# Graph layer with a row-normalised adjacency: late DMA transposes between the last loads, more filling matmuls, and a last chunk cut three to one

### What is the reference?

```python
def reference(x, adj, W):            # x 8x2048x128, adj 2048x2048, W 128x128, all float32
    h = relu(layernorm(x))           # over the 128 features, eps 1e-5
    A = relu((adj + adj.T) * 0.5)
    D = A.sum(axis=1)
    d = where(D > 0, D ** -0.5, 0)
    L = eye(2048) - d[:, None] * A * d[None, :]
    return x + relu(L @ (h @ W))     # for each of the 8 batches
```

### What does the change do?

The DMA transposes of rows 9 and 10 are issued between the loads of shells 12, 13 and 14, those of rows 11 to 15 after the loads of W and of batch 1. Shells 0 to 4 instead of 0 to 2 have their relu and halves done in two pieces. The filling matmuls are 40 at the start, then 12, 20, 6 and 6 (before 32, 6, 12, 6, 6 and 6), and the first-stage lists of all engines are in another order. In the steady batches the product of the previous chunk with W stands after ten row blocks instead of eight where j is 0, and the waits for `g` are put at row blocks 0 and 4. The last chunk is cut into three blocks and one, and the first piece's product with W stands after 12 row blocks of the second piece. Of the reordered lists of VectorE and ScalarE only the beginnings are shown.

```diff
@@ -42,10 +42,11 @@
     RING, DIAG, BANKS, QT, NSLOT = 79, 3, 4, 4, 4
     EARLY, DM = NB // 2, 9
     BY_DMA = [8, 8, 8, 8, 8, 8, 8]
-    SPLIT = 3
+    SPLIT = 5
+    TAIL_FROM = 12
     LN_GROUPS = [(0, 1), (1, 3), (4, 4), (8, 4), (12, 4)]
     HALF = NB // 2
-    HCW = CW // 2
+    END = [(0, BPC - 1), (BPC - 1, 1)]
     LAST = B * NCH - 1
     assert F == P and B % 2 == 0 and NB % BPC == 0
 
...
 
         PE_ORDER = (
-            "W32 T0.0 W6 T0.1 W12 T0.2 T0.3 T0.4 M0.0 W6 T1.0 W6 T1.1 W6 P0.0 T1.2 T1.3 P0.1 P0.2 C0 "
-            "M0.1 T2.0 P0.3 T2.1 T2.2 T2.3 C1 P1.0 P1.1 P1.2 P1.3 T3.0 T3.1 M1.0 T3.2 M1.1 T3.3 M2.0 C2 "
-            "T4.0 P2.0 P2.1 P2.2 T4.1 P2.3 T4.2 M2.1 M3.0 C3 T5.0 P3.0 T5.1 T5.2 M3.1 P3.1 P3.2 P3.3 "
-            "T6.0 C4 T6.1 T6.2 P4.0 P4.1 P4.2 M4.0 P4.3 C5 T7.0 T7.1 T7.2 P5.0 P5.1 P5.2 M5.0 P5.3 T8.0 "
-            "M6.0 T8.1 C6 P6.0 T9.0 P6.1 T9.1 P6.2 C7 P6.3 M7.0 T10.0 T10.1 T11.0 M8.0 C8 P7.0 P7.1 "
-            "P7.2 P7.3 T11.1 P8.0 P8.1 T12.0 P8.2 P8.3 C9 T13.0 M8.1 C10 P9.0 P9.1 M9.0 C11 M9.1 P9.2 "
-            "P9.3 T14.0 P10.0 M10.0 C12 P10.1 P10.2 C13 M10.1 P10.3 M11.0 P11.0 P11.1 M12.0 P11.2 C14 "
-            "P11.3 P12.0 P12.1 T15.0 M13.0 P12.2 P12.3 P13.0 P13.1 P13.2 P13.3 M14.0 P14.0 P14.1 P14.2 "
-            "P14.3 P15.0 P15.1 P15.2 P15.3 "
+            "W40 T0.0 T0.1 W12 T0.2 T0.3 T0.4 W20 M0.0 T1.0 W6 T1.1 W6 P0.0 P0.1 T1.2 P0.2 T1.3 P0.3 "
+            "M0.1 C0 T2.0 T2.1 M1.0 T2.2 C1 T2.3 T3.0 M1.1 T3.1 P1.0 P1.1 T3.2 T3.3 P1.2 M2.0 P1.3 M2.1 "
+            "C2 T4.0 T4.1 P2.0 P2.1 P2.2 T4.2 P2.3 C3 M3.0 T5.0 T5.1 M3.1 P3.0 P3.1 T5.2 P3.2 C4 T6.0 "
+            "T6.1 T6.2 P3.3 P4.0 P4.1 T7.0 M4.0 T7.1 P4.2 P4.3 M5.0 T7.2 C5 C6 P5.0 P5.1 P5.2 P5.3 T8.0 "
+            "T8.1 P6.0 P6.1 P6.2 M6.0 T9.0 T9.1 P6.3 C7 T10.0 P7.0 P7.1 P7.2 P7.3 T10.1 M7.0 C8 M8.0 C9 "
+            "T11.0 P8.0 T11.1 P8.1 P8.2 P8.3 T12.0 C10 T13.0 P9.0 P9.1 P9.2 M8.1 T14.0 M9.0 C11 P9.3 "
+            "M9.1 P10.0 C12 M10.0 T15.0 P10.1 C13 P10.2 M10.1 P10.3 M11.0 P11.0 C14 P11.1 P11.2 P11.3 "
+            "M12.0 P12.0 P12.1 P12.2 P12.3 M13.0 P13.0 P13.1 P13.2 P13.3 M14.0 P14.0 P14.1 P14.2 P14.3 "
+            "P15.0 P15.1 P15.2 P15.3 "
         ).split()
...
             for k in range(EARLY):
                 load_pieces(k)
-                if k % 2 == 0:
+                if k % 2 == 1:
                     load_x0(k // 2 + 1)
-            for k in range(EARLY, NB):
+            for k in range(EARLY, TAIL_FROM):
                 load_shell(k)
-                if k == NB - 2:
-                    sp.dma_start(w_sb[:, :], W).then_inc(w_here, 16)
+
+            def load_w():
+                sp.dma_start(w_sb[:, :], W).then_inc(w_here, 16)
 
             def load_x(b, par):
                 for h in range(2):
@@ -368,12 +370,19 @@
                     sp.wait_ge(adjT_ready, t_before[col + 1])
                 load_x(1, 1)
 
-            for j in range(DM, NB):
-                if j == DM + 2:
-                    load_x1()
-                mirror_late_row(j)
-            if DM + 2 >= NB:
-                load_x1()
+            load_shell(12)
+            mirror_late_row(9)
+            load_shell(13)
+            mirror_late_row(10)
+            load_shell(14)
+            load_shell(15)
+            load_w()
+            load_x1()
+            mirror_late_row(11)
+            mirror_late_row(12)
+            mirror_late_row(13)
+            mirror_late_row(14)
+            mirror_late_row(15)
 
             def store(b, j, par):
                 sp.wait_ge(add_done, NCH * b + j + 1)
@@ -390,10 +399,10 @@
                         store(b, j, j % 2)
             for j in range(NCH - 1):
                 store(B - 1, j, j % 2)
-            for h in range(2):
+            for h, (t, n) in enumerate(END):
                 sp.wait_ge(last_add_done, h + 1)
-                t = (NCH - 1) * BPC + 2 * h
-                sp.dma_start(out_blocks[B - 1, :, t:t + 2, :], o_sb[:, 1, 2 * h:2 * h + 2]).then_inc(stored[1], 16)
+                u = (NCH - 1) * BPC + t
+                sp.dma_start(out_blocks[B - 1, :, u:u + n, :], o_sb[:, 1, t:t + n]).then_inc(stored[1], 16)
...
             sums(0, 0)
+            sums(0, 1)
             statistics_0(0)
-            sums(0, 1)
             sums(0, 2)
             aggregate_0(0)
             sums(0, 3)
-            statistics_0(1)
             sums(0, 4)
-            statistics_0(2)
-            statistics_0(3)
             lo_half(0, 1, 8)
             shifts_0(0)
             degree(0)
             positive(0)
-            aggregate_0(1)
             diagonal(0)
+            diagonal_lo(0)
             g_lo0(0)
-            diagonal_lo(0)
             sums(1, 0)
             sums(1, 1)
             lo_half(0, 8, NB)
+            statistics_0(1)
+            statistics_0(2)
+            statistics_0(3)
+            aggregate_0(1)
             sums(1, 2)
             sums(1, 3)
             lo_half(1, 2, 9)
...
                 u_lo(NCH * (B - 1) + j, j)
 
-            for h in range(2):
-                n = slice(h * HCW, (h + 1) * HCW)
+            def last_u_lo(h):
+
+                t, n = END[h]
+                cols = slice(t * P, (t + n) * P)
                 dve.wait_ge(u_hi_done, LAST + 1 + h)
-                nc.vector.scalar_tensor_tensor(out=u16[:, 1, 1, n], in0=u16[:, 1, 0, n], scalar=U_DOWN,
-                                               in1=acc[:, (NCH - 1) * (1 - h), 0:HCW],
+                nc.vector.scalar_tensor_tensor(out=u16[:, 1, 1, cols], in0=u16[:, 1, 0, cols], scalar=U_DOWN,
+                                               in1=acc[:, (NCH - 1) * (1 - h), 0:n * P],
                                                op0=ALU.mult, op1=ALU.subtract).then_inc(u_lo_done, 1)
-                dve.wait_ge(uw_ready, LAST + 2 + 2 * h)
+
+            def last_relu(h):
+
+                t, n = END[h]
+                dve.wait_ge(uw_ready, LAST + 2 + h)
                 dve.wait_ge(stored[1], 16 * (LAST // 2))
-                k = (NCH - 1) * BPC + 2 * h + 1
-                nc.vector.tensor_scalar(o_sb[:, 1, 2 * h + 1, :], acc[:, 1 + h, 0:P], y_out[:, k:k + 1], 0.0,
+                k = (NCH - 1) * BPC + t + n - 1
+                nc.vector.tensor_scalar(o_sb[:, 1, t + n - 1, :], acc[:, 1 + h, 0:P], y_out[:, k:k + 1], 0.0,
                                         ALU.mult, ALU.max).then_inc(last_relu_done, 1)
+
+            def last_add(h):
+
+                t, n = END[h]
                 dve.wait_ge(last_relu_done, h + 1)
-                dve.wait_ge(relu_out_done, LAST + 1 + h)
-                o = o_sb[:, 1, 2 * h:2 * h + 2]
-                t = (NCH - 1) * BPC + 2 * h
-                nc.vector.tensor_tensor(o, o, xs[1][:, t:t + 2, :], ALU.add).then_inc(last_add_done, 1)
+                if n > 1:
+                    dve.wait_ge(relu_out_done, LAST + 1)
+                o = o_sb[:, 1, t:t + n]
+                u = (NCH - 1) * BPC + t
+                nc.vector.tensor_tensor(o, o, xs[1][:, u:u + n, :], ALU.add).then_inc(last_add_done, 1)
+
+            last_u_lo(0)
+            last_relu(0)
+            last_u_lo(1)
+            last_add(0)
+            last_relu(1)
+            last_add(1)
...
             hi_half(0, 1, 8)
             relu_middle_of_0()
             relu_end_of_0()
-            hi_half(0, 8, NB)
             norm_0(0)
+            mirror(0, 0)
             diagonal_hi(0)
             g_hi0(0)
-            mirror(0, 0)
+            hi_half(0, 8, NB)
             relu_first(1)
             hi_half(1, 2, 9)
             relu_rest(1)
-            hi_half(1, 9, NB)
-            diagonal_hi(1)
             mirror(0, 1)
             norm_0(1)
+            hi_half(1, 9, NB)
+            relu_first(2)
             g_hi0(1)
-            relu_first(2)
             hi_half(2, 3, 10)
+            mirror(1, 0)
...
 
-            for h in range(2):
+            def last_u_hi(h):
+
+                t, n = END[h]
                 act.wait_ge(acc_ready, LAST + 1 + h)
-                nc.scalar.activation(u16[:, 1, 0, h * HCW:(h + 1) * HCW], acc[:, (NCH - 1) * (1 - h), 0:HCW],
+                nc.scalar.activation(u16[:, 1, 0, t * P:(t + n) * P], acc[:, (NCH - 1) * (1 - h), 0:n * P],
                                      ACT.Copy, scale=1.0 / U_DOWN).then_inc(u_hi_done, 1)
-                act.wait_ge(uw_ready, LAST + 1 + 2 * h)
-                act.wait_ge(stored[1], 16 * (LAST // 2))
-                n = (NCH - 1) * BPC + 2 * h
-                nc.scalar.activation(o_sb[:, 1, 2 * h, :], tp[:, 1 - h, 0:P], ACT.Relu, scale=y_out[:, n:n + 1]
-                                     ).then_inc(relu_out_done, 1)
+
+            last_u_hi(0)
+            act.wait_ge(uw_ready, LAST + 1)
+            act.wait_ge(stored[1], 16 * (LAST // 2))
+            for t in range(BPC - 2):
+                n = (NCH - 1) * BPC + t
+                i = nc.scalar.activation(o_sb[:, 1, t, :], tp[:, 1, t * P:(t + 1) * P], ACT.Relu,
```

(292 more changed lines are left out.)

28 lines of the change are left out of this document (removed).

### What did one profiled run look like?

One profiled execution on the slowest core, in us unless ns is written; L12 is line 12 of the kernel. 1 busy time (PEld: TensorE's weight loads), 2 busy tenths in 40 slices (PEclk: granted clock), 3 DMA queues, 4 the chain that ended last, 5 costly groups with the idle time before them and its releaser, 6 DMA issues.

```text
span 409.2 us, 6894 instructions
## 1 busy us (share of the span) xinstructions
PE 394.6 (96%) x2540; PEld 213.4 (52%) x2540; DVE 165.8 (41%) x567; ACT 135.1 (33%) x322; POOL 111.0 (27%) x122
## 2 busy tenths in 40 slices
PE   7798999999999999999999999999999999999996
PEld 7666666545444444444444444444444444444475
DVE  1799898843048003640067004710264005700002
ACT  1688878577303111131104110311113110411121
POOL 0213334455214310451044101431045104420020
PEclk9899999999999999999999999999999999999999
DMA  8999979911500140012201140014001220110001
GB/s 238 344 340 337 340 203 202 182 39 45 164 2 26 53 128 2 26 51 67 63 2 44 32 128 0 26 51 128 0 26 51 60 70 2 31 48 26 27 26 51
DMA packets 66936, 37.63 MB, mean 92 GB/s; under 512 B 16480, under 2 KB 65120, under 8 KB 66912
## 3 DMA queue, kind: packets, MB, share of 16 engines
q1 hardware_dynamic: 66912, 37.30, 33.5%
HBM read 25.23 MB, written 8.39 MB: 82 GB/s over the span
## 4 chain that ended last, share of the span: by engine, by line
PE 62%; DVE 21%; POOL 6%; ACT 5%; issue 4%; DMA 1%; SPq 0%; POOLq 0%; DVEq 0%; ACTq 0%
PE acc L1279 17%; PE acc L1281 17%; PE acc L1280 17%; DVE stage L918 7%; DVE stats L906 5%; POOL rstd L533 4%; PE tp L1249 3%; PE acc L1388 3%; DVE stage L575 2%; DVE mv L911 2%; PE tp L1286 2%; ACT stage L1030 2%; PE tp L1287 1%; PE tp L1288 1%; ACT stage L1062 1%
## 5 line engine op out<-in xcount | busy, mean ns | idle before, releaser
L1279 PE MATMUL acc<-mat,g 128*128 128x512 f16 x496 | 188.0, 379 | 1.6 <-DVE mat L656 1.0
L1280 PE MATMUL acc<-mat,g 128*128 128x512 f16 x496 | 188.0, 379 | 0.0
L1281 PE MATMUL acc<-mat,g 128*128 128x512 f16 x496 | 188.0, 379 | 0.0
L706 DVE SCALAR_TENSOR_TENSOR stage<-stage,acc 128x512 f16<-128x512 f16 x31 | 21.2, 684 | 181.6 <-ACT stage L1062 181.6
L1281 PEld LDWEIGHTS acc<-mat,g 128*128 128x128 f16 x496 | 48.5, 98 | 58.5
L1279 PEld LDWEIGHTS acc<-mat,g 128*128 128x128 f16 x496 | 48.5, 98 | 53.7 <-issue 1.8
L1280 PEld LDWEIGHTS acc<-mat,g 128*128 128x128 f16 x496 | 48.5, 98 | 51.7
L1191 ACT ACTIVATE stage<-tp,y_out 128x128 f32<-128x128 f32 x124 | 35.3, 368 | 87.2 <-PE tp L1288 84.7
L1062 ACT ACTIVATE stage<-acc 128x512 f16<-128x512 f32 x31 | 18.6, 599 | 79.3 <-PE acc L1281 79.3
L1209 ACT ACTIVATE g<-stage 128x1024 f16<-128x1024 f32 x12 | 12.8, 1069 | 71.8 <-DVE stage L918 71.8
L525 POOL TENSOR_TENSOR stage<-stage 128x512 f32<-128x512 f32 x15 | 21.9, 1457 | 51.4 <-ACT stage L1191 51.4
(11 more groups left out here) (82 smaller groups left out, 369.7 us busy)
## 6 DMA issues: line engine op xcount, KB each, us to landing
out_dram<-stage SPq DMA_DIRECT2D x31, 256.0 KB, 2.3
stage<-in_x_dram SPq DMA_DIRECT2D x8, 512.0 KB, 4.9
mat<-in_adj_dram SPq DMA_DIRECT2D x13, 256.0 KB, 7.3
x<-in_x_dram SPq DMA_DIRECT2D x6, 512.0 KB, 4.6
mat<-in_adj_dram SPq DMA_DIRECT2D x11, 192.0 KB, 7.2
stage<-in_adj_dram SPq DMA_DIRECT2D x3, 512.0 KB, 5.7
stage<-in_adj_dram SPq DMA_DIRECT2D x1, 960.0 KB, 7.4
stage<-in_adj_dram SPq DMA_DIRECT2D x1, 896.0 KB, 8.3
```

Of the source, the lines that this page charges most:

```text
L706: nc.vector.scalar_tensor_tensor(out=u16[:, j % 2, 1], in0=u16[:, j % 2, 0], scalar=U_DOWN, in1=acc[:, j, :], op0=ALU.mult, op1=ALU.subtra ...
L1279: nc.tensor.matmul(acc[:, j, :], g[:, par, m, 0, :], blocks(m, a, b, 0), start=(m == 0), stop=False)
L1280: nc.tensor.matmul(acc[:, j, :], g[:, par, m, 1, :], blocks(m, a, b, 0), start=False, stop=False)
L1281: return nc.tensor.matmul(acc[:, j, :], g[:, par, m, 2, :], blocks(m, a, b, 1), start=False, stop=(m == NB - 1))
```

### How fast was the old version?

| | before |
|---|---|
| time, median of 3 runs | 410.77 us (410.75 to 410.92) |
| the profiled execution's own time | 410.94 us |
| its span in the profile | 409.2 us |
| TensorE matmul busy | 394.6 us (96%) |
| VectorE, ScalarE, GpSimd busy | 165.8, 135.1, 111.0 us |
| matmul busy in 10 to 20 us, and granted clock there | 7.33 us, 0.83 |
| matmul busy in 20 to 30, 30 to 40, 40 to 50, 50 to 60 us | 9.31, 8.65, 9.67, 8.86 us |
| matmul busy in 60 to 110 us | 49.51 us |
| matmul busy in 130 to 390 us | 258.83 us |
| DMA rate in the first 50 us | 234 to 348 GB/s |

### What happened to the run time?

Change in run time: -0.51%.

| | before | after |
|---|---|---|
| time, median of 7 runs each | 410.92 us (409.72 to 411.72) | 408.97 us (407.63 to 409.45) |
| ratio, 95% interval | | 0.9949 (0.9931 to 0.9967) |
| the profiled execution's own time, its span | 410.94, 409.2 us | 408.35, 406.4 us |
| first product starts at | 18.09 us | 14.94 us |
| last product's end to the end of the span | 4.60 us | 3.88 us |

The kernel became 1.95 us faster by the medians; the two profiled executions stand 2.6 us apart in their own times and 2.7 us in span (409.15 and 406.44 us), so the traces show the parts of a somewhat larger difference.

What follows compares the result with a forecast made beforehand. The prediction took TensorE to bound the kernel. From 410.8 us it took 1.3 us off for the first stage, added 0.3 us for late transposes and took 0.4 us off for the end: 409.4 us, range 407.2 to 411.9.

Steps and rivals of the forecast that it cites:

- The first product starts 1 to 1.5 us earlier, and some of that is lost: Start of the kernel: more filling matmuls raise TensorE's clock, first product 1 to 1.5 us earlier; first stage gains 1.3 us.
- The pieces and the new order recover perhaps 1 us: From 20 to 60 us: shells 3 and 4 in two pieces and reordered lists recover perhaps 1 of 3.5 us idle.
- The last transposes land about 2 us later, near the products that need them, and take 0.3 us back: Queue of late transposes: two pairs ahead of loads of shells 13 to 15 and batch 1; costs 0.3 us.
- The end gives 0.4 us: Last 5 us: last split's two operations work on 128 columns instead of 256, three matmuls fall away; about 0.4 us saved.
- Nothing for the steady batches: Batches 1 to 7, 130 to 390 us: TensorE idles only 1.17 us, so moved W products and waits count for nothing.

### Why was the prediction right, and which of its steps missed?

The prediction was 409.4 us, faster; measured were 408.97 us. The direction was right, and so were the places where time would be gained and lost. The sizes of three steps were not, and the head start at the beginning, which it named first, is the smaller part of what the first stage gained.

- **Main cause.** The kernel is faster because TensorE loses less time waiting for ScalarE and VectorE from 42 us on: from the column sums of shell 4 to the end of the first stage 2.4 us were lost before and 0.8 us after, 1.6 of the 2.1 us by which the stage became shorter. Two parts of the change do this together, the two pieces for shells 3 and 4 and the new order of the lists. With the pieces taken out of the changed kernel it took 411.46 us (ratio to before 1.0019, interval 0.9995 to 1.0043), and by the column sums of shell 14 it had lost 3.1 us more than the changed kernel. With nothing but the pieces put into the kernel before it took 412.54 us (1.0042, 1.0028 to 1.0056), and had lost 1.4 us more than before at the same place. The traces show why: where VectorE's list has a shell's degree, which needs the whole row, ahead of the low half of the first piece, VectorE waits 0.98 us for the rest of the relu; where the low half stands first it does not wait. That move alone was not tried, nor which of the others in the lists are needed, nor the loads of x for batch 0, which stand one shell later in the queue.
- **The first product starts 1 to 1.5 us earlier, and some of that is lost: the weakest step.** The product came 3.15 us earlier, and 2.6 us of it were gone by 42 us, where the prediction's own figures (1 to 1.5 us, and 1 us for the lists, for 1.3 us in all) leave 0.7 to 1.2 us to be lost. The higher clock was only part of the head start: with the old fillers put back in the changed kernel the first product still came at 16.98 us, against 18.09 us before and 17.57 us in the kernel that had only the pieces added and has the old lists up to there. So the lists are left with 0.6 to 1.1 us. The 2.0 us that the fillers brought shortened nothing up to 75 us, where that kernel had lost 0.2 us less than the changed one; it then waited 0.47 us for a late transpose and took 409.64 us. Part of the loss is the clock again: after waits and one-column sums at 20 to 26 us it was at 1.2 GHz up to about 30 us (granted clock 0.66 from 25 to 30 us). More fillers there kept it high and made the middle of the stage 0.8 us earlier.
- **The pieces and the new order recover perhaps 1 us: mis-sized.** It recovered 1.6 us from 42 us to the end of the stage. With the 0.5 us left of the head start that is 2.1 us for 1.3 us forecast.
- **The last transposes land about 2 us later, near the products that need them, and take 0.3 us back: right in kind.** The very last landed 1.0 us later (84.0 and 85.0 us), those of row 12 2.1 us later, while the products came 2 us earlier. In the trace of the changed kernel the first product of row 12 started 0.1 us after the landing, without a wait. In the trace of the kernel with its last chunk cut two and two, whose first stage is the same, it waited 0.39 us and 0.6 us were lost. With the transposes of rows 9 and 10 back behind the loads the products of rows 11 to 15 had 2.6 us or more to spare, and the kernel took 407.71 us (0.9923, 0.9898 to 0.9947). When more fillers made the middle of the stage 0.8 us earlier, the product of shell 11 waited 0.90 us for its transposes, and the total was 408.54 us. So with this queue order one execution loses nothing to the transposes and another 0.6 us, and a faster stage runs into them. That the order itself costs time is likely from the time to spare, but the intervals of the two kernels overlap.
- **The end gives 0.4 us: right in kind, little more than half in size.** The traces give 0.72 us, and with the last chunk cut two and two again the kernel took 409.67 us, its end 0.72 us longer. The prediction counted the two halves and three matmuls. It left out the last addition (0.43 to 0.29 us) and the last store (from the end of the addition to the end of the span 2.30 to 2.13 us, with 64 KB instead of 128 KB).
- **Nothing for the steady batches: right.** From 130 to 390 us TensorE was busy 258.83 us before and 259.04 us after, and it waited 1.2 us before and 1.0 us after for VectorE's low part ahead of the products with W.

Term by term the traces give 2.1 + 0.7 = 2.8 us, and the spans 2.7 us; the medians give 1.95 us. The profiled execution of the changed kernel took 408.35 us, 0.6 us less than the median, and a wait of row 12 of 0.6 us, which it does not have, would make up that difference. Whether the median executions had it is not recorded. That 409.4 us came out so near is in part luck: the gains of the first stage and of the end were both sized too small, by 0.8 and 0.3 us, and the medians show less than the traces.

### What carries over to other kernels?

An earlier start is worth only what the next bound lets through: subtract the useful work from the clock at several marks before counting a gain at the first of them. Cutting an operation in pieces pays only when the consumer's list has nothing that needs the whole ahead of the first piece; judge the cut and the order as one change. In an order tuned this closely each gain uncovers the next wait within a microsecond, here the late transposes, so look for the next arrival before adding gains up: read not only the waits but how long before its use each transfer landed. A wait that one trace lacks by 0.1 us can stand in the next execution of the same program.

### What did the runs show of the hardware?

- The low clock level came back in the middle of the work, at 26.6 us, after a stretch in which TensorE showed 3.30 of 5 us busy, much of it one-column matmuls; the longest wait there was 0.97 us. 40 fillers of about 0.055 us in that stretch's gaps kept the granted clock at 1.00 up to 30 us.
- A transpose of eight float16 blocks within SBUF (256 KB) held the issuing queue for 1.34 us (median of fourteen), and ten in a row took 15.5 to 17.6 us; they landed 3.1 to 7.6 us after issue. The Trainium skill, page "Advanced Engine Details and Errata", section "X-Bar Transpose (TRN2)", expects 350 to 400 GB/s. The trace does not agree: from 74 to 83 us of the changed kernel, where only transposes were issued and the loads ahead of them had landed, the DMA moved 178 GB/s on average, with its 16 engines busy for most of the stretch.
- In four traces a product that waited for such a transpose started 0.1 us after the later of its two had landed. Three of them show the wait with the releaser "issue", as if TensorE had waited for nothing, and one with a ScalarE instruction; the time of landing has to be looked up beside it.
